# A decoder layer with sixteen experts: the list of expert blocks in two parts, and three smaller moves

**Profiler page.** One profiled execution on the slowest core, in us unless ns is written; L12 is line 12 of the kernel. 1 busy time (PEld: TensorE's weight loads), 2 busy tenths in 40 slices (PEclk: granted clock), 3 DMA queues, 4 the chain that ended last, 5 costly groups with the idle time before them and its releaser, 6 DMA issues. The chain is left out here.

```text
span 1059.9 us, 37440 instructions
## 1 busy us (share of the span) xinstructions
PE 933.3 (88%) x11305; PEld 697.0 (66%) x11306; DVE 826.0 (78%) x2431; ACT 708.2 (67%) x2203; POOL 625.8 (59%) x1238
## 2 busy tenths in 40 slices
PE   3799999999999999999999999999983888888800
PEld 2467777777777777777777777777662666666500
DVE  2378999999999999999999999999883345445448
ACT  3477888888888888888888888888751344444400
POOL 1236666666666666666666666666543377777720
PEclk9999999999999999999999999999996799999955
DMA  5000000000000000000000000000011333333359
GB/s 185 8 15 21 22 28 24 25 25 25 25 23 25 25 27 22 27 22 27 23 27 25 25 25 24 26 23 23 19 54 45 92 103 105 104 104 103 96 190 307
DMA packets 69348, 56.88 MB, mean 54 GB/s; under 512 B 10432, under 2 KB 63424, under 8 KB 69184
## 3 DMA queue, kind: packets, MB, share of 16 engines
q1 hardware_dynamic: 50944, 31.58, 10.3%
q0 software_dynamic: 8704, 17.91, 5.1%
q10 hardware_dynamic: 9536, 5.30, 1.7%
HBM read 32.66 MB, written 24.20 MB: 54 GB/s over the span
## 5 line engine op out<-in xcount | busy, mean ns | idle before, releaser
L1021 POOL DMA_INDIRECT made_rows<-rows_out,rows_in x144 | 137.9, 958 | 65.4 <-issue 38.7
L1007 POOL DMA_INDIRECT sent_rows<-rows_sent,row_i x128 | 130.8, 1022 | 61.0 <-issue 59.2
L756 DVE TENSOR_REDUCE max_x<-PS 128x8 f32<-128x960 f32 x128 | 147.6, 1153 | 4.6 <-PE PS L357 4.4
L369 PE MATMUL PS<-pack_first,z_x 128*120 128x128 f32 x1024 | 148.5, 278 | 1.6 <-DVE z_x L763 1.6
L763 DVE TENSOR_TENSOR z_x<-PS,max_x 128x960 f32<-128x960 f32 x128 | 147.3, 1151 | 2.3
L597 ACT ACTIVATE e_x<-PS 120x512 f32<-120x512 f32 x256 | 141.7, 616 | 6.3 <-PE PS L369 5.9
L357 PE MATMUL PS<-k_x,q_x 32*128 32x480 f32 x512 | 139.3, 620 | 0.0
L593 ACT ACTIVATE xn_ln<-X,shift_ln,rstd_ln 128x128 f32<-128x128 f32 x192 | 91.4, 525 | 70.4 <-POOL shift_ln L973 70.4
L998 POOL TENSOR_TENSOR k_x<-kp_x,pack_first 128x480 f32<-128x480 f32 x64 | 63.4, 990 | 105.3 <-ACT kp_x L651 105.3
L970 POOL TENSOR_TENSOR rstd_ln<-var_ln,minus_half 128x1 f32<-128x1 f32 x192 | 106.5, 555 | 29.5 <-POOL var_ln L967 28.6
L369 PEld LDWEIGHTS PS<-pack_first,z_x 128*120 128x120 f32 x1024 | 116.0, 139 | 4.5 <-DVE z_x L763 1.8
(11 more groups left out here) (151 smaller groups left out, 2234.3 us busy)
## 6 DMA issues: line engine op xcount, KB each, us to landing
rows_in<-sent_rows SPq DMA_DIRECT2D x144, 64.5 KB, 1.9
back<-made_rows SPq DMA_DIRECT2D x32, 256.0 KB, 5.4
X<-x SPq DMA_DIRECT2D x64, 64.0 KB, 1.8
out<-X ACTq DMA_DIRECT2D x32, 128.0 KB, 5.0
ctx_now<-ctx SPq DMA_DIRECT2D x64, 60.0 KB, 1.8
made_rows<-rows_out,rows_in POOLq DMA_INDIRECT x144, 2.3
w_up<-gate_up SPq DMA_DIRECT2D x1, 2048.0 KB, 7.9
sent_rows<-rows_sent,row_i POOLq DMA_INDIRECT x128, 2.4
```

The costliest lines, as they stand in the source:

```text
L369: mm = pe.transpose(TR[c % 2][0:SK, j * P:(j + 1) * P], z_x[:, 4 * c + j, :], ident[:])
L756: nc.vector.tensor_reduce(max_x[:, 8 * half:8 * half + 8], SC[1 - half][:, :, 0:4 * SK].rearrange("p b (h k) -> p b h k", k=SK), AX.X, ALU ...
L1007: nc.gpsimd.indirect_dma_start(sent[:, :], bass.IndirectOffsetOnAxis(row_i[:, s:s + 1], 0), rows_sent[:, s, :], None).then_inc(S["f_sent"] ...
L1021: nc.gpsimd.indirect_dma_start(made[:, :], bass.IndirectOffsetOnAxis(rows_in[:, u, a, D:W].bitcast(U32), 0), rows_out[:, u, a, :], None).t ...
```

**Starting point.**

| | before |
|---|---|
| time, median of 3 runs (lowest to highest) | 1061.29 us (1058.96 to 1064.03) |
| time of the profiled execution | 1061.71 us |
| its span in the profile | 1059.9 us |
| PE busy in the span | 933.3 us (88%) |
| VectorE (DVE) busy | 826.0 us (78%) |
| ScalarE (ACT) busy | 708.2 us (67%) |
| GpSimd (POOL) busy | 625.8 us (59%) |

**Reference program.**

```python
x = x + attention(layernorm(x))           # 64 tiles of 128 tokens, window of 32, sink
x = x + cross_attention(layernorm(x), ctx)
y = layernorm(x)
top_vals, top_idx = top_k(y @ router_w.T, 2)              # 16 experts, two for each token
w_full[token, top_idx] += sigmoid(top_vals)
gate, up = split(y @ gate_up_w[e])                        # for the experts e of a token
out_all = (silu(gate) * up) @ down_w[e]
x = x + sum_e(w_full[:, e] * out_all[:, e]) + shared_expert(y)
```

**Modification.** The list is made in two parts. The first part, 96 blocks, is computed inside steps 62 and 63 from the counts of the first 58 tiles and holds only blocks that are full by then (the quotient is rounded down by adding and subtracting a large constant); it is copied to the table at step 64, and SyncE loads from it as soon as those tiles' rows are written. The second part (the remaining 48 blocks) is computed by VectorE between the operations of the first nine pairs, transposed at pair 11, copied at pair 13; SyncE waits for it, for the last scatters and for all fills before pair 48. The sixteen fills behind the regions move to ScalarE, one in every second of the first 32 pairs, which are now unrolled (16 before). The spare blocks are filled by one DMA near the start in place of 16 DMAs behind the last context load. The halving of `w_down` on GpSimd goes from step 5 to step 1. In each step GpSimd computes `xb_x` and `xb_s` before it copies `rows_sent`, not after.

```diff
+FIRST = 96
+LIST_AT = TILES - 2
+MAGIC = 1.5 * 2.0 ** 23
-HALF_AT = 5
+HALF_AT = 1
         def pairs_of(eng, body):
-            for j in range(2 * RING):
+            for j in range(2 * E):
                 body(j, j % RING)
-            with eng.Fori(2, PAIRS // RING) as r:
+            with eng.Fori(2 * E // RING, PAIRS // RING) as r:
...
# SyncE
             sp.dma_start(ctx_now[:], A["ctx"][0, :, :]).then_inc(S["ctx_in"], 16)
+            sp.dma_start(sent[DUMMY:ROWS, :], A["c_fill"][E * P:, :].bitcast(F32)).then_inc(S["zeroed"], 16)
...
-            for b in range(SPARE):
-                sp.dma_start(sent[DUMMY + b * P:DUMMY + (b + 1) * P, :], ...).then_inc(S["zeroed"], 16)
-            sp.wait_ge(S["zeroed"], 16 * SPARE)
-            sp.wait_ge(S["t_tail"], 1)
-            for e in range(0, E // 2, 2):
-                fill_tail(sp, e)
-            sp.wait_ge(S["f_sent"], 32 * TILES)
-            sp.wait_ge(S["t_table"], 1)
...
+            sp.wait_ge(S["t_table"], 1)
+            sp.wait_ge(S["f_sent"], 32 * (LIST_AT - SKEW["ffn"]))
             for j in range(RING):
-                if j < E // 2:
-                    sp.wait_ge(S[f"tail{j}"], 32)
                 load(j, j)
-                if E // 2 + 2 * j < E:
-                    fill_tail(sp, E // 2 + 2 * j)
...
+            sp.wait_ge(S["f_sent"], 32 * TILES)
+            sp.wait_ge(S["t_filled"], 16 * E)
+            sp.wait_ge(S["t_table"], 2)
+            sp.wait_ge(S["zeroed"], 16)
+            with sp.Fori(FIRST // 2 // RING, PAIRS // RING) as r:
...
# TensorE
+                if isinstance(i, int) and i == LIST_AT + 2:
+                    pe.wait_ge(S["f_base"], b_f)
+                    rows_of(1, FIRST)
+                    pe.wait_ge(S["t_table"], 1)
...
+                if static and j == 11:
+                    rows_of(2, BLOCKS - FIRST)
+                if static and j == 15:
+                    pe.wait_ge(S["t_table"], 2)
...
# ScalarE
-            act.wait_ge(S["t_tail"], 1)
-            for e in range(1, E, 2):
-                fill_tail(act, e)
-
             def pair(j, u):
                 static = isinstance(j, int)
+                if static and j == 1:
+                    act.wait_ge(S["t_tail"], 1)
+                if static and j < 2 * E and j % 2 == 1:
+                    fill_tail(act, j // 2)
...
# VectorE: list_first(p), p = 0 to 10, at five places of steps 62 and 63 and one of step 64
+                if p == 0:
+                    dve.wait_ge(S["f_base"], LIST_AT - SKEW["ffn"])
+                    nc.vector.tensor_tensor(count[:], base[:], base0, ALU.subtract).then_inc(S["t_step"], 1)
+                if p == 1:
+                    dve.wait_ge(S["t_step"], 1)
+                    nc.vector.tensor_scalar(blocks[:], count[:], 1.0 / P, (0.5 - P / 2) / P, ALU.mult, ALU.add).then_inc(S["t_step"], 1)
...
+                if p == 10:
+                    dve.wait_ge(S["t_rows"], 1)
+                    nc.vector.tensor_copy(table[:, :, 0:FIRST // 2], M3[0:1, ...]).then_inc(S["t_table"], 1)
...
             def pair(j, u):
                 static = isinstance(j, int)
+                if static and 0 <= j - 1 < 9:
+                    list_rest(j - 1)
+                if static and j == 13:
+                    list_rest(9)
...
# GpSimd, in each step
+                if runs("xout", i):
+                    nc.gpsimd.tensor_tensor(xb_x[:], tile(X, "xout", i), b_xo[:], ALU.add).then_inc(S["x_xb"], 1)
+                if runs("self", i):
+                    nc.gpsimd.tensor_tensor(xb_s[:], tile(X, "self", i), b_so[:], ALU.add).then_inc(S["s_xb"], 1)
                 if runs("ffn", i):
                     wait(pool, "f_sent", before("ffn", i), 32)
                     nc.gpsimd.tensor_copy(rows_sent[:, :, 0:D], ...).then_inc(S["ln3_sent"], 1)
...
-                if runs("xout", i):
-                    nc.gpsimd.tensor_tensor(xb_x[:], ...)
-                if runs("self", i):
-                    nc.gpsimd.tensor_tensor(xb_s[:], ...)
```

More of the change, by code:

```diff
@@ L60 @@
 AHEAD = 4
-CONSTANTS = 15
+CONSTANTS = 17
 EARLY = 6
-HALF_AT = 5
+HALF_AT = 1
 PACKS = {
@@ L163, in decoder_program @@
         GATE = sb("GATE", [P, TILES, 2])
-        count = sb("count", [P, E]); full = sb("full", [P, E], F16)
-        ends = sb("ends", [P, 2, 2 * E])
+        count = sb("count", [P, E]); blocks = sb("blocks", [P, E])
+        ends = sb("ends", [P, 2, 2 * E]); ends_b = sb("ends_b", [P, 2, 2 * E])
+        clipped = sb("clipped", [P, 2 * E]); taken = sb("taken", [P, E + 1]); weight = sb("weight", [P, E])
         past = sb("past", [P, 2, E]); of = sb("of", [P, 2]); at = sb("at", [P, 2])
-        region_at = sb("region_at", [P, 2]); entries = sb("entries", [P, 2]); table = sb("table", [1, 2, PAIRS], I32)
+        entries = sb("entries", [P, 2]); table = sb("table", [1, 2, PAIRS], I32)
         tail = sb("tail", [1, E], I32)
@@ L188, in decoder_program @@
             f_dn_ps f_done
-            t_step t_full t_blocks t_offsets t_rows t_table t_tail w_half e_xT_ps e_xT e_gu_ps e_th e_g e_h e_hT_ps e_hT e_y_ps e_y
+            t_step t_offsets t_rows t_table t_tail t_filled w_half e_xT_ps e_xT e_gu_ps e_th e_g e_h e_hT_ps e_hT e_y_ps e_y
             g_gate g_sum g_done g_out""".split()
@@ L194, in decoder_program @@
             S[f"e_out{u}"] = sem(f"e_out{u}")
-        for n in range(E // 2):
-            S[f"tail{n}"] = sem(f"tail{n}")
-        assert E // 2 <= RING
         for u in range(GRING):
@@ L263, in fill_tail @@
             r = eng.value_load(tail[0:1, e:e + 1], min_val=0, max_val=DUMMY - P)
-            eng.dma_start(sent[bass.ds(r, P), :], A["c_fill"][e * P:(e + 1) * P, :].bitcast(F32)).then_inc(S[f"tail{e // 2}"], 16)
+            eng.dma_start(sent[bass.ds(r, P), :], A["c_fill"][e * P:(e + 1) * P, :].bitcast(F32)).then_inc(S["t_filled"], 16)
         block = ctx.enter_context(nc.Block())
@@ L288, in _ @@
                 sp.dma_start(ctx_now[:], A["ctx"][t, :, :]).then_inc(S["ctx_in"], 16)
-            for b in range(SPARE):
-                sp.dma_start(sent[DUMMY + b * P:DUMMY + (b + 1) * P, :], A["c_fill"][(E + b) * P:(E + b + 1) * P, :].bitcast(F32)).then_inc(S["zeroed"], 16)
-            sp.wait_ge(S["zeroed"], 16 * SPARE)
-            sp.wait_ge(S["t_tail"], 1)
-            for e in range(0, E // 2, 2):
-                fill_tail(sp, e)
-            sp.wait_ge(S["f_sent"], 32 * TILES)
-            sp.wait_ge(S["t_table"], 1)
             def load(j, u):
@@ L302, in load @@
                     sp.dma_start(rows_in[:, u, a, :], sent[bass.ds(r * P, P), :]).then_inc(S[f"e_in{u}"], 16)
+            sp.wait_ge(S["t_table"], 1)
+            sp.wait_ge(S["f_sent"], 32 * (LIST_AT - SKEW["ffn"]))
             for j in range(RING):
-                if j < E // 2:
-                    sp.wait_ge(S[f"tail{j}"], 32)
                 load(j, j)
-                if E // 2 + 2 * j < E:
-                    fill_tail(sp, E // 2 + 2 * j)
-            with sp.Fori(1, PAIRS // RING) as r:
+            for r in range(1, 3):
+                for u in range(RING):
+                    sp.wait_ge(S[f"e_out{u}"], r * 32)
+                    load(r * RING + u, u)
+            with sp.Fori(3, FIRST // 2 // RING) as r:
+                for u in range(RING):
+                    sp.wait_ge(S[f"e_out{u}"], r * 32)
+                    load(r * RING + u, u)
+            sp.wait_ge(S["f_sent"], 32 * TILES)
[3 more added lines that the diff above has]
+            with sp.Fori(FIRST // 2 // RING, PAIRS // RING) as r:
                 for u in range(RING):
@@ L496, in step, with rows_of @@
                     pe.matmul(M0[:, 0:D], oT_s[:], w_so[:], start=True, stop=True).then_inc(S["s_out_ps"], 1)
-            steps_of(pe, step)
[L501 to L506, removed]
+            def rows_of(part, blocks):
+                pe.wait_ge(S["t_offsets"], part)
+                for r in range(2):
+                    mm = pe.transpose(M3[0:1, 2 * P + r * PAIRS:2 * P + r * PAIRS + blocks // 2], entries[0:blocks // 2, r:r + 1], ident[0:blocks // 2, 0:blocks // 2])
+                mm.then_inc(S["t_rows"], 1)
+            steps_of(pe, step)
             XT, HT = PS[:, 0, :], PS[:, 1, :]
@@ L712, in _ @@
             nc.vector.memset(ends[:], 0.0).then_inc(S["s_const"], 1)
+            nc.vector.memset(ends_b[:], 0.0).then_inc(S["s_const"], 1)
+            nc.vector.memset(taken[:], 0.0).then_inc(S["s_const"], 1)
             nc.vector.memset(k_s[:], 0.0).then_inc(S["s_const"], 1)
             nc.vector.memset(xT_s[:], 0.0).then_inc(S["s_const"], 1)
-            dve.wait_ge(S["s_const"], 6)
+            dve.wait_ge(S["s_const"], 8)
             for hl in range(2):
@@ L748, in aggregate, with summed_up, list_first @@
                 nc.vector.bn_aggr(mv[ln][:], stats[ln][:]).then_inc(S[ln + "_mv"], 1)
+            def summed_up(sums, n):
+                for k, by in enumerate((1, 2, 4, 8)):
+                    dve.wait_ge(S["t_step"], n + k)
```

(92 more changed lines are left out.)

**Predicted.** The boundary of steps and pairs was taken as bound by a serial chain, not a busy engine. The terms -9.9 - 2.5 + 2 + 1 = -9.4 us gave 1052 us, likely 1046.5 to 1058.

**After the run.** New time over old: 0.991, so faster.

The changed kernel takes 1052.06 us (median of 7 runs, 1050.12 to 1057.88) where the kernel before takes 1062.24 (7 runs beside it): a ratio of 0.991, 95% interval 0.9883 to 0.9938. Its profiled execution is one of its longer ones, 1056.64 us with a span of 1054.8; a second profiled execution of the same kernel took 1053.77.

What follows compares the result with a forecast made beforehand.

Steps and rivals of the forecast that it cites:

- the boundary: Between the last step and first pair: first pair needs only the steps' end, nearly all of 811.6 to 821.5 goes, -9.9 us.
- the GpSimd moves: Steps: halving the down weights at step 1 and bias sums ahead of row copies gain about 2.5 us together.
- the early list: Steps 62 to 64: some 16 small VectorE operations and TensorE's stop for the table cost about 2 us.
- the rest of list and fills within the pairs: Pairs: fills on ScalarE and the list's rest on VectorE mostly fit into idle time, costing 1 us.
- two waits: Halving holds GpSimd 1.9 us in a full-pipeline step; VectorE waits 1.09 us for step 66's bias sum; together about -2.5 us.
- I count no further gain in the first pairs: First pairs: TensorE still starts at its lower clock, so no gain beyond the boundary's was counted.
- the strongest way to no gain: Pairs wait for row copies behind fills, 16 x 0.5 us; list waits cost 4 us; near 1061 us; chance within 0.5% 0.16.

**Why the prediction was right, and what its sum missed.**

The prediction said 1052 us by four terms: the boundary -9.9, the GpSimd moves -2.5, the early list +2, the rest of list and fills within the pairs +1. The measured 1052.06 us bears out the mechanism of the main term. That the sum came within 0.1 us is luck: two smaller errors cancelled in it.

**The main cause** is the boundary. The kernel before could not load a block of expert rows before the last tile's rows were scattered, the list made and the first fills issued: TensorE's first pair began 9.95 us after VectorE's last operation of the steps. With 96 blocks that are already full listed from the first 58 tiles, it begins 0.11 us after it. With everything kept but the first loads made to wait for the last scatters, the first pair began 7.15 us after the steps and the kernel took 1058.83 us, 0.9961 of the kernel before where the whole change has 0.990. So about 7 of the 9.85 us are the chain from last scatter to landing to load, and the other 2.8 the list and the fills ahead of the loads. The profile's page of that kernel puts an indirect scatter at 2.4 us from issue to landing. The Trainium skill's page "DMA: Bandwidth & Descriptors", section "Anatomy of one DMA — SWDGE (gpsimd) path", gives a DMA issued by GpSimd a fixed cost of about 2.0 us; the row of 2.4 is near it.

**The GpSimd moves** (halving the down weights at step 1, bias sums ahead of the row copies) were put at 2.5 us by two waits. Alone they measured 0.997 of the kernel before (0.9952 to 0.9987), 3.2 us by the ratio. The halving is borne out: with it in step 5, step 6 took 12.89 us in two traces and 14.29 in the kernel before, where the granted clock fell to 0.88 as well; without it 11.7. The wait of 1.09 us for the bias sum in step 66 is not: with the moves alone it is gone, but the step took 8.94 us where it took 8.80. Where the new order shows is beside the early list: with both GpSimd moves undone in the changed kernel VectorE waited 1.36 us for the bias sum in step 65, and that step took 10.87 us, not 9.42.

**The early list** was put at 2 us. Added alone, with nothing using it, it cost 2.7 us by the ratio (1.0025, 1.0008 to 1.0041), an interval that holds the 2 us. Its trace shows 3.2: 0.8 and 1.15 us in steps 62 and 63, where VectorE has about one idle microsecond a step and that idle time is not where the operations come, and 1.2 us in step 64, where TensorE stops for the table. By the trace this term was somewhat too small.

**The pairs** were to cost 1 us more; as a whole they took less than before. The cost itself came out about right, 0.3 to 1.1 us: from VectorE's `g_e` of pair 4 to that of pair 31, where most of the fills and of the rest of the list lie, the two traces of the changed kernel took 68.86 and 68.04 us and the kernel before 67.78. The step that failed is "I count no further gain in the first pairs". The stretch from the first pair's start to pair 3 shrank from 13.62 to 11.85 and 12.12 us. TensorE did start at its lower clock, as said, but it was back at the upper one 7 to 9 us behind the first pair's start, and in the kernel before 12 to 13. The early loads are not the reason: with the first loads held back until the last scatters, the stretch took 11.84 us too. What that kernel shares with the changed one is that no fills stand between the loads on SyncE's queue, where before the loads of a pair came 3.1 to 3.4 us apart; in the three traces with such fills the clock came back after 9 to 13 us, in the four without after 7 to 9. That the fills alone held it back was not tried. The last 40 pairs gained as well, 99.02 and 99.14 us in place of 100.83, and why is open. So the strongest way to no gain, in which the fills on ScalarE hold the pairs up for 8 us, did not come.

**Not in the sum at all** was step 61, which grew by 3.1 and 3.9 us in the two traces of the changed kernel. GpSimd waits there between two scatters in every kernel, 3.1 to 3.3 us in four and 4.4 to 5.0 in the three that have both the early list and the GpSimd moves, and the granted clock of the step falls from 1.00 to 0.81 and 0.80. Neither part alone lengthened the wait (3.14 us with the early list alone, 3.24 with the GpSimd moves alone), and the list's operations run only behind it. Why it is longer where both are there is open; it was not tested, and three traces against four may mislead. Of the growth, 1.2 and 1.8 us are the longer wait (4.40 and 5.02 us, 3.19 before), the rest goes with the lower clock. It offsets about what the pairs gave. The two traces, 5.1 and 7.9 us shorter than that of the kernel before, fall short of the 10 us between the medians; how long step 61 is in the faster runs was not seen.

**What to carry to other kernels.**

Where a data-dependent list stands between two stages, look for the part of it that is certain early: blocks that are full can be listed, and their rows loaded, while the last tiles still run, and only the rest need wait for the end. Price the hidden work by the idle time at the very place where it goes: an engine 91% busy (10.67 of 11.67 us) charged nearly the full length of each small operation, 1.96 us for 2.1 us of work. When the sum comes out right, check its terms one by one; here the pairs were over 3 us cheaper than counted, step 61 over 3 us dearer, and the two cancelled.

**What the runs showed of the hardware.**

In all seven traces GpSimd waits 3.1 to 5.0 us between the two scatters of one tile in step 61, and in no other step over 2 us. In each a packet of 16 KB of the instruction queue moves in that time, and the second scatter starts 3.9 to 4.3 us behind it, whether the wait is short or long. The packet comes 0.3 to 0.4 us behind the first scatter's start in the four traces with the short wait and 1.6 to 1.8 us behind it in the three with the long one. That GpSimd waits for this packet, its instructions, is the likely reading; it was not tested, and why the packet comes later is open. A wait of that size can cost more than itself: with 3.24 us the step ran at a mean granted clock of 0.89 and took 15.82 us, with 3.19 us at 1.00 and 14.21, where step 62 of the kernel before takes 11.67.
